# A state-space block and a feed-forward block: the next chunk's evacuations in seven portions instead of four, and the first weight load of the second stage in pieces

**Trace summary.** How to read it: one execution, slowest core, us unless ns; L and a number is a source line. 1 busy time by engine, 2 the same in 40 slices (tenths; PEclk the granted TensorE clock), 3 DMA queues, 4 the chain that set the end, 5 groups by cost and what they waited for, 6 DMA issues and landing times.

```text
span 8085.4 us, 62710 instructions; the slowest of 8 cores (8038.8 to 8085.4 us)
## 1 busy us (share of the span) xinstructions
PE 3490.2 (43%) x18720; PEld 1865.1 (23%) x18720; DVE 4743.4 (59%) x3817; ACT 2974.6 (37%) x7133; POOL 615.8 (8%) x514
## 2 busy tenths in 40 slices
PE   3234514324151432515234251523411278867888
PEld 2223312213031221303122030311300022222222
DVE  1002787878878788787877879787789200000000
ACT  3332444344444434444444444444443122212222
POOL 0100001100000110000010000001000100000000
PEclk9996757667575665757666575766755588888888
DMA  5983314122131322314132231413210333343322
GB/s 114 153 152 110 111 52 118 71 74 93 49 114 54 112 78 66 98 44 124 63 93 84 61 107 40 122 67 87 90 46 14 61 99 99 94 104 96 102 91 92
DMA packets 591401, 707.66 MB, mean 88 GB/s; under 512 B 421359, under 2 KB 421359, under 8 KB 552160
## 3 DMA queue, kind: packets, MB, share of 16 engines
q1 hardware_dynamic: 561024, 608.48, 24.9%
q0 software_dynamic: 30048, 95.17, 7.1%
HBM read 707.33 MB, written 71.84 MB: 96 GB/s over the span
## 4 chain that ended last, share of the span: by engine, by line
DVE 26%; PE 23%; ACT 14%; DMA 12%; DVEq 11%; issue 5%; another core or an unknown queue 1%; ACTq 1%; POOL 0%; POOLq 0%; SPq 0%
DVE hc L794 10%; DVEq L800 10%; ACT dA L714 9%; PE ps_xz L591 7%; PE ps_h L982 6%; DVE dbx L772 5%; DMA w_r<-w2T_scr 4%; DMA w1s_r<-win1s_scr 4%; DVE hc L805 4%; PE ps_xz L607 3%; PE ps_oB L1014 3%; DMA win_r<-winT_scr 3%; DVE hc L807 2%; DVE hc L809 1%; PE ps_h L985 1%
## 5 line engine op out<-in xcount | busy, mean ns | idle before, releaser
L714 ACT ACTIVATE dA<-delta,a_sb 128x256 f16<-128x256 f32 x4096 | 1660.3, 494 | 1468.9 <-DVE hc L796 1466.3
L772 DVE TENSOR_TENSOR dbx<-vv,brep 128x4096 bf16<-128x4096 bf16 x256 | 586.9, 2293 | 1157.8 <-ACT dA L714 1138.8
L591 PE MATMUL ps_xz<-xT,w1s_r 128*128 128x256 bf16 x8192 | 1046.9, 290 | 357.4 <-ACT xc L668 189.8
L794 DVE TENSOR_TENSOR_SCAN hc<-dA,dbx 128x2048 bf16<-128x2048 f16 x256 | 1132.7, 4425 | 19.4 <-issue 1.0
L384 PE MATMUL ps_wo<-wout_r,ybuf 128*128 128x512 bf16 x1024 | 386.2, 523 | 1748.9 <-DVE ybuf L819 1645.5
L796 DVE TENSOR_TENSOR_SCAN hc<-dA,dbx 128x2048 bf16<-128x2048 f16 x256 | 1139.1, 4450 | 0.0
L591 PEld LDWEIGHTS ps_xz<-xT,w1s_r 128*128 128x128 bf16 x8192 | 829.9, 103 | 546.3 <-issue 387.6
L545 POOL TENSOR_TENSOR vv<-delta,xc 128x256 bf16<-128x256 f32 x256 | 459.5, 1827 | 2746.1 <-ACT delta L702 2746.1
L576 PE MATMUL ps_tr<-ident,x_bf 128*128 128x128 bf16 x256 | 68.6, 268 | 1299.3 <-ACT xT L653 1259.3
L805 DVE TENSOR_TENSOR hc<-hc,crep 128x4096 bf16<-128x4096 bf16 x256 | 598.2, 2337 | 20.7 <-issue 2.0
L384 PEld LDWEIGHTS ps_wo<-wout_r,ybuf 128*128 128x128 bf16 x1024 | 100.8, 114 | 2023.9 <-issue 1996.3
(11 more groups left out here) (115 smaller groups left out, 3485.0 us busy)
## 6 DMA issues: line engine op xcount, KB each, us to landing
w1s_r<-win1s_scr SPq DMA_DIRECT2D x256, 1024.0 KB, 5.1
w_r<-w2T_scr SPq DMA_DIRECT2D x512, 256.0 KB, 3.3
win_r<-winT_scr SPq DMA_DIRECT2D x256, 256.0 KB, 3.0
wout_r<-woutT_scr SPq DMA_DIRECT2D x256, 256.0 KB, 2.6
win1s_scr<-p_stage SPq DMA_DIRECT2D x64, 256.0 KB, 3.2
brep<-bc_scr POOLq DMA_DIRECT2D x16, 1024.0 KB, 8.3
crep<-bc_scr POOLq DMA_DIRECT2D x16, 1024.0 KB, 12.6
out<-outsb SPq DMA_DIRECT2D x32, 512.0 KB, 3.6
```

Source lines behind the costliest of these rows:

```text
L591: jx = t.matmul(pst[:], w1s_ring[jj % 2][:, (k4 * NKD + kt) * P:(k4 * NKD + kt + 1) * P], xT[par][:, kt * TE + 1 + k4:kt * TE + 1 + k4 + T ...
L714: jx = s.activation(da_t[:, n * T:(n + 1) * T], delta[dt % 8][:], AF.Exp, scale=a_sb[:, dt * NST + n:dt * NST + n + 1])
L772: jx = v.tensor_tensor(dbx[0][:].rearrange("p (n t) -> p n t", n=NST), vv[par][:, dt * T:(dt + 1) * T].unsqueeze(1) .broadcast_to([P, NST, ...
L794: jx = v.tensor_tensor_scan(hc[:, 0:HT], dA[jd % 2][:, 0:HT], dbx[0][:, 0:HT], 0.0, OP.mult, OP.add)
```

**Starting point.**

| | us |
|---|---|
| time, median of 2 runs (lowest, highest) | 8141.2 (8117.4, 8165.0) |
| the profiled execution's own time | 8088.7 |
| its span, slowest core | 8085.4 |
| VectorE busy (share of the span) | 4743.4 (59%) |
| TensorE matmul busy | 3490.2 (43%) |
| ScalarE busy | 2974.6 (37%) |
| GpSimd busy | 615.8 (8%) |

**Task.**

```python
def attn(x):                        # x: (b, l, 1024), D_INNER 2048, D_STATE 16
    xc, z = jnp.split(jnp.einsum('bld,ed->ble', x, W_in), 2, axis=-1)
    xc = silu(causal_depthwise_conv4(xc, conv_w) + conv_b)
    xp = jnp.einsum('bld,ed->ble', xc, W_x)
    delta = softplus(xp[..., -1:] * w_dt + b_dt)
    B_in, C = xp[..., :16], xp[..., 16:32]
    dA = jnp.exp(delta[..., None] * A)
    dBx = (delta * xc)[..., None] * B_in[:, :, None, :]
    # scan over l: h = dA_t * h + dBx_t ;  y_t = einsum('bdn,bn->bd', h, C_t)
    y = (ys + D_param * xc) * silu(z)
    return jnp.einsum('ble,de->bld', y, W_out)

def ffn(x):                         # D 1024, H 4096, m1 and m2 of rank 4, from 16 tokens of x
    h = einsum('bsd,hd->bsh', x, W1) + scale * einsum('bsd,bhd->bsh', x, m1) + b1
    h = gelu(h)
    return einsum('bsh,oh->bso', h, W2) + scale * einsum('bsh,boh->bso', h, m2) + b2

x = layernorm(x + attn(x))
x = layernorm(x + ffn(x))
```

**Change tried.** In stage A the 32 evacuations of the next chunk, which stood by eight behind the `dA` of blocks 6 to 9, stand by 5, 5, 5, 5, 4, 4 and 4 behind the `dA` of blocks 6 to 12. In stage B the load of `W1` is eight transfers of 1 MB instead of one of 8 MB, with the first two slabs of `W2` issued behind the second and the next two behind the last; TensorE waits for `W1` ahead of its first use of it and no longer ahead of the transposes.

```diff
@@ ScalarE, stage A
                         if 2 <= dt < 6:
                             for j2 in range(4 * (dt - 2), 4 * (dt - 2) + 4):
                                 prep_trev(nxt, j2)
-                        elif 6 <= dt <= 9:
-                            for mm in range(8 * (dt - 6), 8 * (dt - 6) + 8):
+                        elif 6 <= dt <= 12:
+                            sched = [5, 5, 5, 5, 4, 4, 4]
+                            m0 = sum(sched[:dt - 6])
+                            for mm in range(m0, m0 + sched[dt - 6]):
                                 prep_evac(nxt, mm)
                         if dt == 13:
                             prep_xpev(nxt)
@@ SyncE, stage B
-            i = sy.dma_start(out=w1t_sb[:].rearrange("p (k h) -> p k h", k=NKD),
-                             in_=w1T_scr.rearrange("k p h -> p k h"))
-            ev.inc(i, "hd", 16)
+            def w1chunk(kt):
+                i = sy.dma_start(out=w1t_sb[:, kt * H:(kt + 1) * H], in_=w1T_scr[kt])
+                ev.inc(i, "hd", 16)
+
+            def w2slab(jj):
+                kt = jj % NKH
+                if jj >= 4:
+                    ev.wait(sy, f"wo2K_{jj - 4}")
+                j = sy.dma_start(out=w2_ring[jj % 4][:], in_=w2T_scr[kt])
+                ev.inc(j, f"w2r{jj % 4}", 16)
+                ev.mark(f"w2ld_{jj}", f"w2r{jj % 4}")
+
+            w1chunk(0)
+            w1chunk(1)
+            w2slab(0)
+            w2slab(1)
+            for kt in range(2, NKD):
+                w1chunk(kt)
             ev.mark("bw_ld", "hd")
+            w2slab(2)
+            w2slab(3)
...
                         if jj >= 4:
-                            ev.wait(sy, f"wo2K_{jj - 4}")
-                        j = sy.dma_start(out=w2_ring[jj % 4][:], in_=w2T_scr[kt])
-                        ev.inc(j, f"w2r{jj % 4}", 16)
-                        ev.mark(f"w2ld_{jj}", f"w2r{jj % 4}")
+                            w2slab(jj)
@@ TensorE, stage B
-            ev.wait(t, "bw_ld")
             for i2 in range(nB):
...
                 ev.wait(t, f"e2pm_{b}")
+                if i2 == 0:
+                    ev.wait(t, "bw_ld")
                 for m in range(NMH):
```

**Outcome.** Faster: a run takes 6.4% less time than it did.

| | before, us | after, us |
|---|---|---|
| median time | 8171.4 (10 runs) | 7656.0 (12 runs) |
| ratio, 95% interval | | 0.9361 (0.9315 to 0.9406) |
| the profiled execution's own time | 8088.7 | 7634.6 |
| its span, slowest core | 8085.4 | 7632.7 |
| stage A, median of the eight cores | 5574.5 | 5076.1 |

What follows compares the result with a forecast made beforehand. Stage A was taken as bound by VectorE, 18.5 us a block, and its waits for dA; 26 to 34 us less in 15 chunks made 390 to 510 us, of which 390 was taken: 7750 us, between 7650 and 7900.

Steps and rivals of the forecast that it cites:

- The stage and the wait: Stage A: VectorE sets the end; its waits for dA, 573 us, lie in 15 chunks, 38 us each.
- The length of a portion: Stage A, ScalarE: of five evacuations two products are ready, three come 4 to 6 us apart; with dA 25 us against 18.5.
- The lag of 6 or 7 us: Stage A, each of three or four blocks: mostly absorbed, as ScalarE is about a block ahead; 4 to 12 of 38 us left.
- The last step: Stage A: of a gain of 390 to 510 us in 15 chunks, 390 was taken, for slips elsewhere in the chunk.
- Stage B: Start of stage B: first activations land some 5 us after W1 in any case; earlier transposes gain 0 to 10 us.
- The other side, a lower clock: TensorE, pausing in seven blocks, needs 7.5 us per product; stall per chunk grows 15 us, time 8360 us; chance of slower 0.02.

**Why the prediction fell short.**

**The cause.** VectorE waited for `dA`, and `dA` waited in ScalarE's program behind a portion of eight evacuations, each of which waits for a product of TensorE. ScalarE's timeline of the kernel before, behind block 7 of one chunk:

```profile
3002.66 1.28 ACT L668 ACT_TABLE_LOAD   x1
3003.95 0.66 ACT L668 ACTIVATE xc<-ps_xz 128x256 bf16<-128x256 f32 x2
3008.46 0.38 ACT L668 ACTIVATE xc<-ps_xz 128x256 bf16<-128x256 f32 x1 [3.85 <-PE ps_xz L595]
...
3031.36 0.38 ACT L668 ACTIVATE xc<-ps_xz 128x256 bf16<-128x256 f32 x1 [3.45 <-PE ps_xz L595]
3031.77 1.28 ACT L714 ACT_TABLE_LOAD   x1
3033.06 6.49 ACT L714 ACTIVATE dA<-delta,a_sb 128x256 f16<-128x256 f32 x16
```

VectorE had gone on to the following block at 2999.08 us, so that the buffer of this `dA` was free all the while, and it sat idle for 19.68 us until the `dA` was made. The products of x (`m` 0 to 15, 33 matmuls each) came 3.8 to 6.1 us apart in this chunk, those of `z` (8 matmuls each) 1.4 to 3.6 us apart.

With the change, the idle times ahead of blocks 1 to 15 of a chunk fell from 39.0 to 5.4 us and the chunk from 351.2 to 317.6 us, 504 us in the 15 chunks that prepare a next one; the median time fell from 8171.4 to 7656.0 us. With the new portions alone and stage B untouched the ratio was 0.9395 (0.9366 to 0.9424). With stage B's part alone it was 0.9969 (0.9925 to 1.0013), which cannot be told from no effect. With portions of 8, 8, 4, 3, 3, 3 and 3 over the same seven blocks a chunk took 340.0 us, and the 23 us wait ahead of block 8 was there again. With x products of 8 matmuls instead of 32 and a quarter of their weights (three of the four taps of the convolution left out), the old portions of eight cost 11.6 us of waits in a chunk instead of 39.0. So two things are needed for the stall: a long queue ahead of `dA` in one engine's order, and a slow producer in front of that queue. Either one taken away removes most of it.

A page of the Trainium skill, PSUM — Partial Sum Buffer, says under Engine vs sequencer instructions that the queues of ScalarE, VectorE and GpSimd are strict FIFO; by that rule a `dA` whose inputs are ready cannot pass an evacuation that waits. The rows above agree: ScalarE stood idle six times in that portion, 3.45 to 5.56 us each, and the `dA` was made behind all six.

**The stage and the wait: right.** The prediction took 573 us of waits for `dA`, 38 us in each of 15 chunks, as all that can be won in stage A. That was the whole account. One reading in it is too general: it has TensorE release an evacuation every 4 to 6 us ahead of blocks 8, 9 and 10, but ahead of 9 and 10 stood portions of `z`, with a product every 1.4 to 3.6 us, which made 11.5 of the 39.0 us. Its sum did not suffer, since it counted the slow pace only for three or four blocks of the new order.

**The length of a portion: right for the first, and the total in part by luck.** The prediction put two products ready, three at 4 to 6 us, and with the next `dA` 25 us against VectorE's 18.5 us. The traces show 25.7 us behind block 6 in the mean. The lag of 6 or 7 us in each of three or four blocks was to be absorbed by ScalarE's lead of about a block, with 4 to 12 us left of 38. Measured, ScalarE's lead (from the end of a `dA` to the start of VectorE's `dbx` with it) is 18.7 us at block 6, 13.9 at block 7, 3.3 at block 8 and used up at block 9, and the waits left are 0.6 and 2.6 us ahead of blocks 8 and 9; with the small gaps ahead of every block it is 5.4 us. Two terms that the prediction did not have nearly cancel here: behind block 7 ScalarE also makes a quarter of `delta`, so that the portion with its `dA` takes 29.6 us, 3.9 us more than behind block 6, and VectorE's block 6 takes 20.8 us instead of 18.5, because GpSimd's products fall into it (see below), which gives ScalarE 2.3 us back.

**The last step: wrong, and it is the one that failed.** From 26 to 34 us in a chunk the sum was 390 to 510 us, and the forecast then took its lowest value, 390, "for slips elsewhere in the chunk". This term was given up to 120 us with no row behind it, and it measured nothing: the chunk became 33.6 us shorter, exactly as much as the waits for `dA` did (39.0 - 5.4 = 33.6), so the gain was 504 us in 15 chunks. The prediction's own terms also spoke for the upper half: three lags of 6.5 us against a lead of 18.5 leave 1 us of the 38, four leave 7.5. With 504 us the time is 8141 - 504 = 7637 us instead of 7750. The measured ratio of 0.9361 makes 7621 us of the 8141.2 us that the forecast started from, below its lower bound of 7650, which allowed a gain of 491 us, less than the upper end of the sum it was made from. The plain median after, 7656.0 us, stands just above that bound only because the kernel before came out slower too in the later runs, 8171.4 us.

**Stage B: right as far as the trace shows.** Nothing or up to 10 us was forecast, because the first activations land behind `W1` in any case. They landed 48.5 us after their issue (49.2 before), and the first matmul with `W1` came 102.3 us behind the end of stage A (100.6 before), medians of the cores. By its ratio the kernel with this part alone was 25 us faster, with an interval from 61 us faster to 11 us slower, so the time alone does not settle it. The small transposes start earlier, and TensorE then waits 55 us for the activations.

**The other side, a lower clock: it did not come.** It was feared that TensorE, with a pause in every block, would need 7.5 us for a product. The mean granted clock over stage A, by core, was 0.63 to 0.64 before and 0.64 to 0.65 after, and the mean matmul of these products took 290 ns and 292 ns. No x product in stage A took over 6.6 us in either kernel. A pause costs the first product behind it, in TensorE's timeline of the kernel after:

```profile
3097.27 3.67 PE L591 MATMUL ps_xz<-xT,w1s_r 128*128 128x256 bf16 x32 [1.35 <-DMA w1s_r<-win1s_scr]
...
3105.88 6.00 PE L591 MATMUL ps_xz<-xT,w1s_r 128*128 128x256 bf16 x32 [4.73 <-ACT xc L668]
...
3112.03 3.69 PE L591 MATMUL ps_xz<-xT,w1s_r 128*128 128x256 bf16 x32
```

The product behind a pause of 4.73 us takes 6.00 us, the next 3.69. These 2.3 us lie in the first wait of ScalarE's portion (6.18 us in this one). Such a first wait stood there before the change as well (6.11 us in one portion), so it was in the rows that the prediction counted with.

**What to carry to other kernels.**

When an engine does two jobs in one program order, one of which waits for a slow producer, divide the waiting job so that a portion with the next piece of the urgent job takes no longer than one period of the bounding engine, or longer by no more than its lead can absorb. Add up the portion from the timeline: what is ready at its start, what comes at the producer's pace, the urgent piece, and whatever else the engine does in that block. If that sum has been made and the lead is counted in it, do not subtract again for unnamed slips.

A load that is cut into pieces and a wait that is moved back gain only what the next wait behind it allows: look at when the other inputs of the first operation land.

**What the runs showed of the hardware.**

**TensorE's clock in stage B differs from core to core.** From the first matmul with `W1` on, the mean granted clock of a core lay between 0.79 and 0.89 in the profiled executions of the kernels before and after and of the four kernels of the experiments, and the same work took 1614 to 1722 us. The stretch from there to the end, on one core before, and on one after (length us, busy us and instructions of TensorE, of its weight loads, VectorE, ScalarE and GpSimd, the granted clock, DMA share, GB/s):

```profile
6432.00:8085.00 1653.00, 1301.04 (x5216) 472.87 (x5216) 100.32 (x135) 363.29 (x791) 23.56 (x29) 0.88 0.33 95
```

```profile
5931.00:7632.00 1701.00, 1366.08 (x5120) 486.72 (x5213) 100.75 (x135) 362.88 (x791) 23.74 (x29) 0.82 0.31 92
```

This is why the two profiled spans differ by 453 us and not by the 498 us of stage A. Nothing ties it to the change: after it, other cores ran this stretch at 0.88 in 1627.4 to 1651.6 us, with stage B's part alone two cores had 0.82, and with stage B untouched and the new portions alone one core had 0.79. The cores with the lower means come in neighbouring pairs: 2 and 3 before; 2 and 3, 4 and 5 after; 6 and 7 with stage B's part alone; 0 and 1, 4 and 5 with the new portions alone. These cores have stretches in which the clock record reads 0.81, between the two levels of 0.5 (1.2 GHz) and 1 (2.4 GHz), and the others have none in stage B: from 7000 to 7100 us after the change the mean was 0.82 on core 2 and 1.00 on core 6. What sets it was not tried.

**Less work lowered the clock.** With x products of 8 matmuls instead of 32 the granted clock from 1500 to 5000 us was 0.56, where it was 0.65 before and 0.66 after the change. The median matmul of the x products took 417 ns against 272 ns. A quarter of the matmuls is thus not a quarter of the time.

**A switch of ScalarE's tables costs 1.3 us.** In one portion after the change the last evacuation ends at 3092.57 us, the load runs from 3092.59 to 3093.87, and the exponentials begin at 3093.89. A page of the Trainium skill, ScalarE: Activation LUTs, in What ACT_TABLE_LOAD costs, gives 1283 ns for the load and another 1380 ns of drain. The load agrees to the digit; no drain of that length is seen in these rows.

**GpSimd's products depend on where they fall.** The same eight products of 128x256, second half of a chunk, in GpSimd's timeline before and after:

```profile
3003.04 16.14 POOL L545 TENSOR_TENSOR vv<-delta,xc 128x256 bf16<-128x256 f32 x8 [134.62 <-ACT delta L702]
```

```profile
3104.15 10.88 POOL L545 TENSOR_TENSOR vv<-delta,xc 128x256 bf16<-128x256 f32 x8 [120.40 <-ACT delta L702]
```

Before, they began during VectorE's first scan of a block (3002.07 to 3006.4 us); after, they began in the middle of its second scan (3101.88 to 3106.28) and ran on beside the shorter operations. The block of VectorE that they fell into took 20.9 us before and 20.8 after, where the block ahead of it took 18.4, so nothing of the gain comes from here by itself. Taken singly, the first two of the eight products took 3.93 and 4.78 us before, and the first took 2.59 us after; each of the three had begun beside a scan and ended half a microsecond behind that scan's end. All 376 products that began during a scan in the trace of the kernel before, on all cores, ended 0.46 or 0.47 us behind it, and products with no VectorE operation beside them took 0.66 us. A product that meets a scan thus waits for its end.
